# Channel gate's tiny products placed among the convolutions of q and k, with its activations and a table load in another order on ScalarE

## The diff under test

TensorE: the gate's first product stands ahead of q's last tap instead of behind it, the second behind k's first tap instead of behind k's second. ScalarE: the gate's Gelu and Tanh stand ahead of q's squares, and the load of the logarithm's table stands ahead of k's squares instead of behind them. No instruction is added or removed.

```diff
             convolve(CNN)
             pe.wait_ge(qkv_ready, 1)
-            convolve(Q)
+            convolve(Q, range(TAPS - 1))
             pe.wait_ge(loaded["pack_r"], 16)
             pe.wait_ge(cg_ready, 1)
             narrow(TINY_BANK, 0, part("ci1"), pooled[:]).then_inc(ci1_in, 1)
+            convolve(Q, (TAPS - 1,))
             pe.wait_ge(qkv_ready, 2)
-            convolve(K, range(TAPS - 1))
+            convolve(K, (0,))
             pe.wait_ge(ci_ready, 1)
             narrow(TINY_BANK, 1, part("ci2"), ci_hidden[:]).then_inc(ci2_in, 1)
-            convolve(K, (TAPS - 1,))
+            convolve(K, range(1, TAPS))
             pe.wait_ge(qkv_ready, 3)
             convolve(V, range(TAPS - 1))
...
             fn(cg[:], bank(CONV_BANK[CNN]), ACT.Gelu, bias=part("dw_b"), accum_out=pooled[:]).then_inc(cg_ready, 1)
-            act.wait_ge(qs_ready, 1)
-            fn(junk[0][:], qs[:], ACT.Square, accum_out=sums[:, 1:2]).then_inc(squares_ready, 1)
             act.wait_ge(ci1_in, 1)
             fn(ci_hidden[:], ps[:, TINY_BANK, 0:1], ACT.Gelu, bias=part("ci_b1"), scale=1.0 / (H * W)).then_inc(ci_ready, 1)
             act.wait_ge(ci2_in, 1)
             act.wait_ge(small_ready, 2)
             fn(gate[:], ps[:, TINY_BANK, 1:2], ACT.Tanh, bias=half_ci_b2[:], scale=0.5).then_inc(gate_ready, 1)
+            act.wait_ge(qs_ready, 1)
+            fn(junk[0][:], qs[:], ACT.Square, accum_out=sums[:, 1:2]).then_inc(squares_ready, 1)
+            table(LOG_EXP)
             act.wait_ge(ks_ready, 1)
             fn(junk[1][:], ks[:], ACT.Square, accum_out=sums[:, 2:3]).then_inc(squares_ready, 1)
-            table(LOG_EXP)
             act.wait_ge(clipped, 1)
             fn(norms[:], norms[:], ACT.Ln).then_inc(rnorm_ready, 1)
```

## The computation

```python
x = gelu(ln2d(conv1x1(inp, p1_w, p1_b)))
x_cnn, attn_in = jnp.split(x, 2, axis=1)
x_cnn = gelu(dwconv3x3(x_cnn, dw_w, dw_b))
pooled = x_cnn.mean(axis=(2, 3), keepdims=True)
ch_ia = sigmoid(conv1x1(gelu(conv1x1(pooled, ci_w1, ci_b1)), ci_w2, ci_b2))   # channel gate
q, k, v = jnp.split(dwconv3x3(conv1x1(attn_in, qkv_w, qkv_b), qdw_w, qdw_b), 3, axis=1)
v = ch_ia * v
q, k = q / norm(q), k / norm(k)              # over all pixels
attn = softmax(einsum('bhcn,bhdn->bhcd', q, k) * temp)   # 2 x 2 for each of 8 heads
out = einsum('bhcd,bhdn->bhcn', attn, v)
```

## Baseline

| | |
|---|---|
| time, median of 3 runs | 79.96 us (79.6 to 80.45) |
| profiled execution | 79.89 us |
| its span, slowest core (core 4) | 78.1 us; the cores lie between 77.2 and 78.1 us |
| granted TensorE clock, mean of the cores | 0.993 to 1.000 of full speed |
| busy: TensorE / VectorE / ScalarE / GpSimd | 68.4 / 36.8 / 44.3 / 6.8 us |
| core 4, 18.4 to 20.3 us: TensorE / VectorE / ScalarE busy | 1.20 / 1.46 / 1.14 of 1.90 us |

### One profiled run, no edit

The page is one execution under the profiler, slowest core; times in us unless marked ns, Lnnn a source line. Parts: engine busy times, 40 slices in busy tenths (PEclk is TensorE's granted clock), DMA queues, the critical chain, the costliest instruction groups (busy, mean ns, idle before and its releaser), DMA issues.

```text
span 78.1 us, 1711 instructions; the slowest of 8 cores (77.2 to 78.1 us)
## 1 busy us (share of the span) xinstructions
PE 68.4 (88%) x716; PEld 43.1 (55%) x716; DVE 36.8 (47%) x100; ACT 44.3 (57%) x76; POOL 6.8 (9%) x16
## 2 busy tenths in 40 slices
PE   4997999998698967999999999998989899998640
PEld 4763889543396535744776565433543654575510
DVE  4500228144469240452986000846998990483230
ACT  6002795134995396446963902929397699304940
POOL 7000930930000000000000000000000000000000
PEclk9999999999999999999999999999999999999999
DMA  0989997000000000000000000000000000000002
GB/s 12 101 252 286 311 292 280 19 0 0 0 0 8 4 0 0 0 0 0 0 0 4 0 8 0 0 0 8 0 0 0 0 8 0 0 0 0 0 0 76
DMA packets 1255, 3.26 MB, mean 42 GB/s; under 512 B 272, under 2 KB 528, under 8 KB 1248
## 3 DMA queue, kind: packets, MB, share of 16 engines
q1 hardware_dynamic: 1248, 3.16, 14.6%
HBM read 3.02 MB, written 0.15 MB: 40 GB/s over the span
## 4 chain that ended last, share of the span: by engine, by line
PE 63%; ACT 16%; DMA 7%; DVE 6%; issue 3%; ACTq 1%; SPq 0%; DVEq 0%
PE ps L476 7%; DMA pack_x_sb<-pack_x 7%; PE ps L296 5%; PE ps L340 5%; PE ps L513 4%; PE ps L485 4%; PE ps L300 4%; PE ps L571 4%; PE ps L440 4%; PE ps L500 3%; ACT dt L720 3%; PE ps L598 3%; PE ps L494 2%; PE ps L393 2%; PE ps L325 2%
## 5 line engine op out<-in xcount | busy, mean ns | idle before, releaser
L296 PE MATMUL ps<-idle 128*128 128x128 f32 x58 | 9.1, 306 | 1.0 <-DVE idle L780 1.0
L296 PEld LDWEIGHTS ps<-idle 128*128 128x128 f32 x58 | 8.4, 215 | 1.5 <-DVE idle L780 1.0
L476 PE MATMUL ps<-x_tok,pack_d_sb 64*64 64x288 f32 x96 | 6.8, 410 | 0.1
L340 PE MATMUL ps<-xa,pack_q_sb 128*32 128x288 f32 x48 | 6.5, 407 | 0.0
L340 PE MATMUL ps<-xb,pack_q_sb 128*32 128x288 f32 x48 | 6.4, 407 | 0.0
L938 DVE SCALAR_TENSOR_TENSOR yb<-xc,pack_c_sb,zs 128x576 f32<-128x576 f32 x4 | 3.2, 814 | 6.5 <-ACT xc L712 6.5
L712 ACT ACTIVATE xc<-ps,pack_c_sb 128x576 f32<-128x576 f32 x4 | 2.7, 738 | 4.6 <-PE ps L485 4.6
L476 PEld LDWEIGHTS ps<-x_tok,pack_d_sb 64*64 64x64 f32 x96 | 3.6, 132 | 3.0 <-issue 1.9
L513 PE MATMUL ps<-yb,pack_d_sb 128*128 128x288 f32 x16 | 4.7, 426 | 0.3 <-ACT dt L720 0.3
L300 PE MATMUL ps<-sq,mean 128*128 128x288 f32 x12 | 3.8, 427 | 0.8 <-ACT sq L688 0.6
L513 PEld LDWEIGHTS ps<-yb,pack_d_sb 128*128 128x128 f32 x16 | 2.8, 189 | 2.3 <-ACT dt L720 0.7
(11 more groups left out here) (195 smaller groups left out, 138.7 us busy)
## 6 DMA issues: line engine op xcount, KB each, us to landing
pack_r_sb<-pack_r SPq DMA_DIRECT2D x1, 966.5 KB, 9.4
pack_d_sb<-pack_d SPq DMA_DIRECT2D x1, 544.0 KB, 10.6
pack_q_sb<-pack_q SPq DMA_DIRECT2D x1, 408.0 KB, 6.6
pack_c_sb<-pack_c SPq DMA_DIRECT2D x1, 373.5 KB, 11.1
pack_b_sb<-pack_b SPq DMA_DIRECT2D x1, 330.0 KB, 6.0
pack_x_sb<-pack_x SPq DMA_DIRECT2D x1, 288.0 KB, 5.3
out<-fin SPq DMA_DIRECT2D x2, 72.0 KB, 1.6
pack_a_sb<-pack_a SPq DMA_DIRECT2D x1, 34.5 KB, 1.9
```

The source lines that it names most:

```text
L296: mm(ps[:, b, 0:P], idle[:], idle[:], start=True, stop=True)
L340: last = mm(bank(CONV_BANK[g], HALF, slice(C * t, C * (t + 1))), weights[:, k, a], (xb if a else xa)[:, HH * c + k:HH * (c + 1) + k, 0:G], ...
L476: mm(bank(2 * SLOT[d] + kind, HALF, part_rows(h)), w_conv[rows, k, block], window(d, k)[rows], start=(k == 0), stop=False)
```

## Timing with the edit

The edit saved 0.67% of the run time.

| | before | after |
|---|---|---|
| time, median of 14 runs each | 80.08 us (79.6 to 81.7) | 79.59 us (79.07 to 80.62) |
| ratio, 95% interval | | 0.9933 (0.9905 to 0.9961) |
| profiled execution | 79.89 us | 79.61 us |
| its span, slowest core | 78.1 us (core 4) | 77.8 us (core 5) |
| first convolution matmul, slowest core | 13.44 us | 13.68 us |

What follows compares the result with a forecast made beforehand. A chain of short hand-overs, not any engine's throughput, bounds the kernel where the change acts. Ln begins 0.35 us sooner, but TensorE's filler then binds, so 0.3 us come off: 79.65 us, range 79.2 to 80.1.

Steps and rivals of the forecast that it cites:

- a chain of hand-overs from k's end through the squares and the table to Ln: TensorE ends k, VectorE copies, ScalarE squares and loads the table for 1.28 us; Ln and the mixing weights follow.
- k would end about 0.3 us earlier: On TensorE, k's last tap no longer stands behind the gate's second product, which waits 0.26 us for ScalarE.
- about 0.1 us of stall paid at the gate's first product: On TensorE, `pooled` is read out when q's first two taps are nearly through, so this product stalls perhaps 0.1 us.
- its time of 17.05 us for the second product: The gate's second product on TensorE runs at about 17.05 us, and the gate is done near 17.6.
- the wait for the table ahead of Ln goes: Ln's input, there at 20.81 us, waits for the table; with the load ahead of k's squares this wait goes.
- ScalarE, with the load now in series with the gate, and not VectorE's dot products, would release the sums: Gate 17.6, q's squares 18.1, table 19.4, k's squares 20.0 us; ScalarE then releases the sums' product at about 20.1.
- The size of that step: Sums' product at about 20.1 instead of 20.28 us; Ln near 20.67 instead of 21.02, 0.35 us less.
- TensorE's filler (matmuls on an idle tile) would then bind the first product with the mixing weights: TensorE's filler would end at 23.4 us instead of 23.57 and bind that product; 0.3 us taken off.
- The way to slower: Gate hand-overs 0.6 us later, or a longer TensorE pause costing granted clock, delay the sums: about 80.3 us.
- The 1.1 us: Forecast length of TensorE's pause ahead of the sums, against 0.70 us before.
- The first half of the danger: With the table load in series with the gate, gate hand-overs 0.6 us later would bring the sums later than before.
- The second half: TensorE's longer pause ahead of the sums, about 1.1 us against 0.70, might cost granted clock.

## Afterwards

### Why the prediction was right, and where it fell short

The main cause, shown: the gate's Gelu no longer stands behind q's squares on ScalarE, so TensorE no longer waits for it in the midst of k. Times with a plus sign are us behind the first convolution matmul. Between the first convolution matmul and the first product with the mixing weights the kernel took 10.25 us before and 9.72 us after on every core, 0.53 us less, which agrees with the measured gain (80.08 to 79.59 us, ratio 0.9933, interval 0.9905 to 0.9961). With the gate's activations moved ahead of q's squares and nothing else this stretch took 9.78 us, so 0.47 us come from that alone: the gate's second product started at +3.97 instead of +4.42 us, and k's copy at +4.77 instead of +5.24. The other two parts, the gate's products at earlier places on TensorE and the logarithm's table loaded ahead of k's squares, add 0.06 us, and only together: with the products moved as well the stretch took 9.87 us, with the table load moved as well 10.12 us. The two of them without the exchange on ScalarE were not run together; alone they gave 10.89 us (products) and 10.13 us (table).

- That a chain of hand-overs from k's end through the squares and the table to Ln bounds this stage: right. Ln and the mixing weights both moved by 0.53 us.
- That k would end about 0.3 us earlier, as its last tap no longer stands behind a product that waits for ScalarE: right in mechanism, a little small, and near partly by luck. k's copy started 0.38 us earlier. The two figures that the prediction names, 0.26 us of wait gained and about 0.1 us of stall paid at the gate's first product, leave less than 0.2; the 0.3 fits only its time of 17.05 us for the second product (0.81 us sooner, with one more tap of 0.5 us behind it). Measured, the wait was worth 0.47 us: its row counts 0.26 us of idle time from a modelled matmul end, while the starts of the matmuls and the product show 0.45. The earlier places of the products cost 0.09 us (k's copy at +4.77 us without them, +4.86 with them).
- That the wait for the table ahead of Ln goes: right. Ln followed the tiny product that adds up the sums by 0.74 us before and by 0.57 us after, 0.17 us less.
- That ScalarE, with the load now in series with the gate, and not VectorE's dot products, would release the sums: right. In the changed kernel the wait of 0.71 us ahead of the sums' product ends with k's squares.
- The size of that step failed. The prediction put the sums' product at about 20.1 us instead of 20.28, 0.2 us earlier; it came 0.36 us earlier, and Ln 0.53 us earlier instead of 0.35. The sum was built of rounded durations put end to end, and most were a little too long: the second product came at +3.55 us, not +3.61; q's squares ended 0.42 us behind Tanh, not 0.5, since their record began while that of Tanh still ran (17.73 and 17.83 us); k's squares ended 0.56 us behind the load, not 0.6; the sums' product started 0.05 us behind k's squares, not 0.1. Only the step from the second product to the end of Tanh was too short (0.55 us, measured 0.60); the load, at 1.3 us, was right.
- That TensorE's filler (matmuls on an idle tile) would then bind the first product with the mixing weights, so that only 0.3 us stay: wrong. The filler moved by 0.37 us, and the first product still started 0.06 us behind the end of the mixing weights' instruction, as before (+10.19 to +10.25 us, then +9.66 to +9.72). The chain of waits names the filler as its last step, but its end there (23.44 us) is modelled, and lies 0.04 us behind the start of the product that it would hold up. With the change's table load put back behind k's squares the filler ended at +9.75 us and the product came only at +9.87, again 0.06 us behind the weights. In all seven kernels and on every core it started 0.05 or 0.06 us behind the weights, whether the filler's modelled end lay about 0.12 us ahead of it or about 0.04 us behind its start. This step and the one ahead of it are the 0.23 us by which the forecast gain fell short of the measured 0.53.
- The forecast time, 79.65 us, lay near the measured 79.59 us partly by luck: the kernel before, at a median of 79.96 us in the 3 runs then at hand, measured 80.08 us over 14. As a difference the forecast was 0.3 us and the measured one about 0.5.
- The way to slower, by a late gate or by a longer pause of TensorE that costs granted clock, did not come: the gate's hand-overs were not late, the pause ahead of the sums' product was 0.71 us (0.70 before) instead of 1.1, and the granted clock stayed at 1.00, its 2.4 GHz level, between 13.5 and 24 us on all eight cores. The 1.1 us did not follow from the prediction's own sum either: k 0.3 us and the sums 0.2 us earlier make the pause about 0.8. The first half of the danger was real, though smaller than put: with the table early, the gate's activations first and the products at their old places, the load began 0.40 us later than in the changed kernel, the pause was 1.20 us and the stretch 10.12 us, which loses 0.40 of the 0.53 us but is still shorter than before. The second half did not show: in that run, too, the granted clock stayed at 1.00 between 13.5 and 24 us on all eight cores.

The table load itself took 1.28 us in every run, and in the changed kernel it began 0.02 us behind the end of ScalarE's instruction ahead of it, and the next activation began 1.30 us behind its start (18.25, 18.27 and 19.57 us). The Trainium skill's page "ScalarE: Activation LUTs", section "What ACT_TABLE_LOAD costs", states 1283 ns for the load, with which the trace agrees, and a drain of about 1380 ns on top; the trace shows no such drain here, and the measurement decides.

### What to carry to other kernels

When a tiny operation feeds a busy engine, look at what stands ahead of it in the program order of the engine that makes its input: here q's squares behind the gate's two activations instead of ahead of them were worth 0.47 us, while moving the consumer earlier without it cost 0.64 us. A load taken out of one wait lengthens the chain that it now stands in, and pays only as far as that chain is early: a table load of 1.28 us shifted ahead of k's squares alone gained 0.12 us, and with the gate early on ScalarE but its products late it lost 0.34 us against leaving the load where it was. Where an early stage jitters between cores and runs, compare a stretch between two instructions on all cores: here it repeated within 0.03 us, while the time of a run varied from run to run of one kernel by more than the 0.5 us that the change gave.

### What the runs showed of the hardware that was not expected

The first convolution matmul came between 12.56 and 13.44 us on the cores of the kernel before and between 12.14 and 14.93 us on those of the five experiments, though no edit lies ahead of it. In the run with only the table moved, the slowest core, core 6, began its convolutions 2.54 us behind the earliest, core 0 (14.93 against 12.39 us), and its span was 2.6 us longer (79.5 against 76.9 us). Its timeline, TensorE ahead of the convolutions:

```profile
6.76 2.26 PE L316 MATMUL ps<-pack_x_sb,w_p 128*128 128x288 f32 x4 [0.75 <-DMA pack_x_sb<-pack_x]
8.82 1.82 PE L300 MATMUL ps<-sq,mean 128*128 128x288 f32 x4
```

The same core of the changed kernel:

```profile
5.77 1.14 PE L316 MATMUL ps<-pack_x_sb,w_p 128*128 128x288 f32 x4
7.08 1.21 PE L300 MATMUL ps<-sq,mean 128*128 128x288 f32 x4 [0.17 <-ACT sq L638]
```

The input came late (a wait of 0.75 us for its DMA), and the four products behind it took twice as long, 2.26 us against 1.14, although the granted clock stands at 1.00 in that stretch of both profiles. In both, four products of the same shape at 3.3 us took 2.29 us, so both cores began at the slower pace and the late one kept it for longer. The late core began these products 0.99 us later than the other and its convolutions 2.36 us later; the rest of the delay is slower matmuls that the clock's rows do not show. Why this core ran them so was not tried and stays open.
